# Block-diagonal keys written by DMA, and the causal selection of four heads in two GpSimd instructions

**Profiler page.** The page is one execution under the profiler, slowest core; times in us unless marked ns, Lnnn a source line. Parts: engine busy times, 40 slices in busy tenths (PEclk is TensorE's granted clock), DMA queues, the critical chain, the costliest instruction groups (busy, mean ns, idle before and its releaser), DMA issues.

```text
span 941.3 us, 23514 instructions
## 1 busy us (share of the span) xinstructions
PE 793.2 (84%) x6290; PEld 590.8 (63%) x6290; DVE 783.5 (83%) x2516; ACT 589.6 (63%) x1349; POOL 551.1 (59%) x1345
## 2 busy tenths in 40 slices
PE   1799999889999989999999898999999789996470
PEld 0466766666666666666666666666667367765470
DVE  7778899899989888898999898989886688884681
ACT  1477777777777777777777677777776324341351
POOL 5266666666666566666666666666567137776424
PEclk9999999999999999999999999999999799999595
DMA  9000000000000000000000000000000281111210
GB/s 262 10 1 1 2 1 1 0 0 0 0 0 0 0 0 0 0 0 0 0 0 0 0 0 0 0 0 0 0 1 2 58 257 45 34 45 30 55 52 21
DMA packets 27521, 20.71 MB, mean 22 GB/s; under 512 B 4384, under 2 KB 22560, under 8 KB 27488
## 3 DMA queue, kind: packets, MB, share of 16 engines
q1 hardware_dynamic: 24368, 18.97, 7.0%
q0 software_dynamic: 3120, 1.35, 0.7%
HBM read 11.24 MB, written 9.08 MB: 22 GB/s over the span
## 4 chain that ended last, share of the span: by engine, by line
PE 42%; DVE 18%; issue 16%; ACT 13%; POOL 8%; DMA 1%; DVEq 0%; POOLq 0%; ACTq 0%
PE ps_o L1164 6%; PE ps_a L1140 6%; ACT k_diag L943 6%; PE ps_a L1141 5%; PE ps_w L1105 5%; POOL slot_tok L866 5%; PE ps_w L1098 5%; ACT probs L959 4%; DVE xn L512 4%; PE ps_s L1151 4%; PE ps_s L1152 3%; DVE neg_max L435 3%; PE ps_o L1169 3%; DVE at L512 2%; PE ps_b L1181 2%
## 5 line engine op out<-in xcount | busy, mean ns | idle before, releaser
L818 POOL TENSOR_SCALAR_AFFINE_SELECT probs<-probs 128x256 f32<-128x256 f32 x512 | 213.2, 416 | 258.2 <-ACT probs L959 255.0
L435 DVE TENSOR_REDUCE neg_max<-ps_a 128x2 f32<-128x512 f32 (+1 forms) x384 | 260.7, 686 | 50.1 <-PE ps_a L1141 44.0
L959 ACT ACTIVATE probs<-ps_s 128x384 f32<-128x384 f32 x512 | 245.1, 494 | 69.9 <-PE ps_s L1152 63.9
L1141 PE MATMUL ps_a<-k_diag,qT_max 128*128 128x512 f32 x384 | 224.9, 586 | 0.0
L1151 PE MATMUL ps_s<-qT,k_diag 128*128 128x256 f32 x512 | 181.4, 354 | 6.3 <-ACT probs L959 6.2
L1140 PE MATMUL ps_a<-mask_sb,eye_b 128*128 128x512 bf16 x384 | 150.3, 391 | 8.8 <-ACT qT_max L951 5.2
L821 POOL TENSOR_SCALAR_AFFINE_SELECT probs<-probs 128x128 f32<-128x128 f32 x512 | 149.2, 291 | 0.0
L1152 PE MATMUL ps_s<-qT,k_diag 128*128 128x256 f32 x512 | 143.3, 280 | 0.0
L1151 PEld LDWEIGHTS ps_s<-qT,k_diag 128*128 128x128 f32 x512 | 97.4, 190 | 36.2 <-ACT probs L959 20.6
L1105 PE MATMUL ps_w<-eye_r,aug 128*128 128x128 f32 x768 | 93.0, 252 | 19.7 <-ACT k_diag L943 8.1
L1152 PEld LDWEIGHTS ps_s<-qT,k_diag 128*128 128x128 f32 x512 | 97.3, 190 | 17.3
(11 more groups left out here) (156 smaller groups left out, 1480.3 us busy)
## 6 DMA issues: line engine op xcount, KB each, us to landing
x_dram<-x_sb SPq DMA_DIRECT2D x1, 4096.0 KB, 16.8
out_x<-fin SPq DMA_DIRECT2D x16, 256.0 KB
w_sb<-in_w SPq DMA_DIRECT2D x8, 256.0 KB, 4.2
slot_tok<-lot_tok,lot_slot POOLq DMA_INDIRECT x64
mask_f<-in_masks SPq DMA_DIRECT2D x1, 512.0 KB, 3.7
ow_sb<-in_ow SPq DMA_DIRECT2D x2, 256.0 KB, 4.4
b_sb<-in_b SPq DMA_DIRECT2D x1, 512.0 KB, 4.2
x_sb<-in_x SPq DMA_DIRECT2D x1, 384.0 KB, 3.3
```

Of the source, the lines that this page charges most:

```text
L435: v.tensor_reduce(o, i, AX.X, ALU.max, negate=True).then_inc(max_done, 1)
L818: gp.affine_select(out=d, in_=d, compare_op=ALU.is_ge, fill=zero, base=0, pattern=[[0, 2], [1, P]], channel_multiplier=-1)
L959: s.activation(probs[j % NPB][:], ps_s[j % 2][:, P:4 * P], ACT.Exp, scale=SM_SCALE).then_inc(exp_done, 1)
L1141: mm(bank, q, keys, start=False, stop=True).then_inc(sa_done, 1)
```

**Timings so far.**

| what | before |
|---|---|
| median of three runs | 944.39 us |
| profiled execution, its own time | 942.99 us |
| its span in the profile | 941.3 us |
| PE busy | 793.2 us (84%) |
| VectorE (DVE) busy | 783.5 us (83%) |
| ScalarE (ACT) busy | 589.6 us (63%) |
| GpSimd (POOL) busy | 551.1 us (59%) |
| 300 to 500 us: PE, DVE, ACT, POOL busy | 180.8, 180.0, 147.0, 124.5 us |
| PE's waits for DVE at L1203, nine steps | 12.6 us |

**Task.**

```python
# per sequence: h = layernorm(x); q, k = rotary(h @ Wq.T), rotary(h @ Wk.T); v = h @ Wv.T
scores = einsum('bhqd,bhkd->bhqk', q, k) * 8 ** -0.5
mask = (j > i) | (j < i - 127)              # i: query, j: key
attn = softmax(where(mask, -inf, scores))
out = einsum('bhqk,bhkd->bhqd', attn, v)    # joined over heads
x = x + layernorm(out @ Wo.T + bo)
# then the router picks one of 8 experts (160 places each), others take a shared layer;
# x = x + layernorm(that)
```

**Modification.** The keys of one half are now copied from PSUM to a new tile `kT` by one ScalarE instruction, and SyncE issues four DMAs, one for each block of 32 partitions, that write them into `k_diag`. The query transposes wait for the copy, and the row maxima's matmuls for the DMAs. The probabilities of four heads share one tile, and GpSimd selects in them with two instructions after the fourth exponential. The load of the rest of x moves from SyncE to ScalarE.

```diff
+        kT = [sb(f"kT{i}", [P, 2, T], F32R, held=phase1) for i in range(2)]
-        probs = [sb(f"probs{i}", [P, 3 * P], held=phase1) for i in range(NPB)]
+        probs = [sb(f"probs{i}", [P, HG, 3 * P], held=phase1) for i in range(2)]
...
# SyncE
-            sp.dma_start(xs[:, first:, :], xt[:, first:, :]).then_inc(x_rest, 16)
+            def spread_k(b, par, half):
+                sp.wait_ge(kT_ready, 2 * b + half + 1)
+                for c in range(HG):
+                    q = slice(32 * c, 32 * c + 32)
+                    sp.dma_start(k_diag[par][q, 2 * half:2 * half + 2, c, :].bitcast(F32),
+                                 kT[half][q].bitcast(F32)).then_inc(spread[half], 16)
+            with sp.Fori(0, B // 2) as k:
+                for par in range(2):
+                    for half in range(2):
+                        spread_k(k * 2 + par, par, half)
...
# VectorE
-                    if f2 and k == 2:
-                        spread_k(n + 1, 1 - par, 1, (3,))
-                if f1:
-                    spread_k(n + 2, par, 0, (2, 3))
...
# GpSimd
-            def causal(b, j):
-                pool.wait_ge(exp_done, J + 1)
+            def causal(b, g):
+                pool.wait_ge(exp_done, NH * b + HG * g + HG)
...
-                                 pattern=[[0, 2], [1, P]], channel_multiplier=-1)
+                                 pattern=[[0, HG], [0, 2], [1, P]], channel_multiplier=-1)
-                                 pattern=[[-1, P]], channel_multiplier=1).then_inc(sel_done, 1)
+                                 pattern=[[0, HG], [-1, P]], channel_multiplier=1).then_inc(sel_done, 1)
...
-                    if has(n):
-                        causal(n, j)
+                    if has(n) and j % HG == HG - 1:
+                        causal(n, j // HG)
...
# ScalarE
-            def spread_k(b, par, half, c, last_c):
+            def evict_k(b, half):
                 act.wait_ge(kt_done, 2 * b + half + 1)
...
+                wait(act, spread[half], 16 * HG * b)
+                s.copy(kT[half][:], ps_w[:, half].rearrange("p (g t) -> p g t", t=T)).then_inc(kT_ready, 1)
...
+            act.dma_start(x_sb[:].rearrange("p (n d) -> p n d", d=D)[:, first:, :],
+                          x.rearrange("(n p) d -> p n d", p=P)[:, first:, :]).then_inc(x_rest, 16)
...
# PE
-                    pe.wait_ge(kdiag_act, 2 * b + half + 1)
-                    pe.wait_ge(kdiag_dve, 2 * b + half + 1)
+                    pe.wait_ge(kT_ready, 2 * b + half + 1)
...
                 if u in (0, 6):
                     pe.wait_ge(qtmax_ready, 2 * b + 1 + u // 6)
+                    pe.wait_ge(spread[u // 6], 16 * HG * (b + 1))
...
-                pe.wait_ge(sel_done, NH * b + HG * g + HG)
+                pe.wait_ge(sel_done, G * b + g + 1)
```

More of the change, by code:

```diff
@@ L274, in layer_kernel @@
         kt_done = sem("kt_done")
-        kdiag_act = sem("kdiag_act")
-        kdiag_dve = sem("kdiag_dve")
+        kT_ready = sem("kT_ready")
+        spread = [sem(f"spread{i}") for i in range(2)]
         qt_done = sem("qt_done")
@@ L414, in rotary @@
                                 ALU.mult).then_inc(rope_parts, 1)
[L416 to L423, removed]
             def row_max(b, u):
@@ L808, in keep_v @@
                 gp.tensor_copy(v_aug[par][:, :, :, 0:DH], v_raw[:]).then_inc(vaug_ready, 1)
-            def causal(b, j):
-                J = NH * b + j
-                pool.wait_ge(exp_done, J + 1)
+            def causal(b, g):
+                pool.wait_ge(exp_done, NH * b + HG * g + HG)
                 settle(pool, pool_passed)
-                pr = probs[j % NPB]
-                d = pr[:, 0:2 * P].rearrange("p (a q) -> p a q", a=2)
+                pr = probs[g % 2]
+                d = pr[:, :, 0:2 * P].rearrange("p h (a q) -> p h a q", a=2)
                 gp.affine_select(out=d, in_=d, compare_op=ALU.is_ge, fill=zero, base=0,
-                                 pattern=[[0, 2], [1, P]], channel_multiplier=-1)
-                e = pr[:, 2 * P:3 * P]
+                                 pattern=[[0, HG], [0, 2], [1, P]], channel_multiplier=-1)
+                e = pr[:, :, 2 * P:3 * P]
                 gp.affine_select(out=e, in_=e, compare_op=ALU.is_ge, fill=zero, base=-1,
-                                 pattern=[[-1, P]], channel_multiplier=1).then_inc(sel_done, 1)
+                                 pattern=[[0, HG], [-1, P]], channel_multiplier=1).then_inc(sel_done, 1)
             def keep_xn2T(b):
@@ L958, in exps @@
                     wait(act, pv_done, G * b + j // HG + 1 - NPB // HG)
-                s.activation(probs[j % NPB][:], ps_s[j % 2][:, P:4 * P], ACT.Exp,
+                s.activation(probs[j // HG % 2][:, j % HG], ps_s[j % 2][:, P:4 * P], ACT.Exp,
                              scale=SM_SCALE).then_inc(exp_done, 1)
@@ L988, in step @@
                     if f2 and j == 1:
-                        spread_k(n + 1, 1 - par, 1, 0, 2)
+                        evict_k(n + 1, 1)
                     if b2 and j == 1:
@@ L993, in step @@
                         evict_xnT(n + 2)
[L994 to L997, removed]
                     if f2 and j == 3:
@@ L1016, in step @@
                     if f1 and j == 13:
-                        spread_k(n + 2, par, 0, 0, 1)
+                        evict_k(n + 2, 0)
                     if has(n) and j == 13:
                         evict_oT(n, 2)
-                    if f1 and j == 13:
-                        spread_k(n + 2, par, 0, 1, 1)
                     if f1 and j == 15:
@@ L1031, in step @@
                         hidden_relu(i, i)
+            first = 3 * TT
+            act.dma_start(x_sb[:].rearrange("p (n d) -> p n d", d=D)[:, first:, :],
+                          x.rearrange("(n p) d -> p n d", p=P)[:, first:, :]).then_inc(x_rest, 16)
             steady(act, step)
@@ L1163, in values @@
                     q = slice(32 * c, 32 * c + 32)
-                    mm(ps_o[q, 0:T], v_aug[par][:, 0, j, :], probs[j % NPB][:, P:3 * P], start=True,
+                    mm(ps_o[q, 0:T], v_aug[par][:, 0, j, :], probs[g % 2][:, c, P:3 * P], start=True,
                        stop=False, tile_position=(0, 32 * c))
@@ L1168, in values @@
                     q = slice(32 * c, 32 * c + 32)
-                    last = mm(ps_o[q, P:T], v_aug[par][:, 1, j, :], probs[j % NPB][:, 0:P], start=False,
+                    last = mm(ps_o[q, P:T], v_aug[par][:, 1, j, :], probs[g % 2][:, c, 0:P], start=False,
                               stop=True, tile_position=(0, 32 * c))
```

**Predicted.** PE and VectorE, both 90% busy, together hold the 22.05 us attention step; 31 us over 31 steps, 0 to 10 us for selection and a few us either way at the start gave 973 us, range 944 to 1000 us.

**After the run.** Change in run time: +9.7%.

The changed kernel takes 1033.98 us, the median of four runs (1031.77 to 1041.03), beside 944.19 us for the kernel before. The ratio is 1.0969, with a 95% interval of 1.0924 to 1.1015: slower by 90 us.

What follows compares the result with a forecast made beforehand.

Steps and rivals of the forecast that it cites:

- the first of these terms: Attention steps: moving the keys to DMA makes each step 1.0 us longer, 31 us over 31 steps.
- the second: GpSimd's selection in the attention: it starts after the fourth exponential, values come about 1.1 us later, costing 0 to 10 us.
- the keys' new path: Half 0's keys, transposes to first read: copy, semaphores, issues and DMA flight take 5.3 us where 3.6 us were available.
- a faster end: Attention: SBUF transfers land in 1.5 us, keys arrive in time, about 920 us; chance of over 0.2% faster 0.14.
- PE's wait of 1.4 us for VectorE: PE's one long wait in an attention step, at line 1203; VectorE's relief of 2.1 us would remove it if keys arrive early.
- The length of that path: Half 0's keys: copy about 0.6 us, semaphores 0.3, three issues at about 0.47, fourth DMA's flight 3.0; 5.3 us in all.
- the 1.7 us by which the forecast had it late: PE reaches the first row maximum about 1.7 us late each attention step, waiting for half 0's keys.
- the one copy that VectorE no longer does: Between first row maximum and the output addition PE waits for: one VectorE copy fewer, saving 0.7 us a step.
- The path's part of the sum: Attention step: 1.7 us late at the first row maximum less 0.7 us off VectorE, 1.0 us a step, 31 us over 31.
- The selection of four heads in two instructions: GpSimd in the attention: four heads take 1.8 us instead of 2.8, but start after the fourth exponential; costs 0 to 10 us.
- The start: The kernel's start, before the steady attention steps: may differ by a few us either way.

**Why the direction was right and the time too low.**

The forecast was 973 us (944 to 1000); the kernel takes 1034 us against 944 us before. The main cause of the loss is the fall of TensorE's clock after PE's new idle time: with eight dummy matmuls in PE's wait for the keys, and nothing else altered, the changed kernel takes 991.6 us, so the lower clock is worth 42 of the 90 us. The forecast had no term for it. The other 48 us are 20 for the keys by DMA at the full clock and 27 for the selection of four heads beside them. Without the fall of the clock the time would have lain within the range, but partly by luck: the first of these terms was forecast too high (31 us) and the second too low (0 to 10 us).

- The forecast said that the keys' new path (ScalarE's copy, three DMA issues, the fourth DMA's flight) ends after PE wants them: right. PE waits 1.94 us in a step for the DMA. With DMAs only for the second half of the keys, where 7.8 us lie between their transposes and their use, and with the selection by head, the wait is gone and the kernel takes 925.9 us, below the one before. The forecast named a faster end, about 920 us at 0.8 us a step, for keys that arrive in time. Here it is 0.80 us a step, but by another way: only one of VectorE's three copies is gone, and PE's wait of 1.4 us for VectorE, which the forecast took away in that case, is still there.

- The length of that path, forecast at 5.3 us, measured 4.85 us: the issues of transfers within SBUF follow each other every 0.64 us and not every 0.47, but the last one lands 2.05 us after its issue and not 3.0 us, which had been read from a load from HBM. PE came to the wait earlier than forecast (2.9 us after the transposes instead of 3.6); its next transposes, which waited 0.21 us for a copy of the keys before, no longer wait. So PE idled longer than the 1.7 us by which the forecast had it late, but the first row maximum came later by only 1.1 us (7.01 us after the output addition, with PE kept busy, instead of 5.93).

- The forecast took off 0.7 us a step for the one copy that VectorE no longer does between the first row maximum and the next output addition: measured so, 16.11 to 15.41 us, in the run with the keys by DMA alone and PE kept busy. The path's part of the sum, 1.7 - 0.7 = 1.0 us a step and 31 us in all, was in truth 1.1 - 0.7 = 0.4 us a step; that kernel takes 964.2 us, 20 us above the one before, of which the steps make 12.

- The clock, the step that failed: the forecast's sum took PE's idle time as lost time and nothing more, and priced all of PE's later matmuls at their durations before. In the changed kernel the pair of row-maximum matmuls that takes 0.39 and 0.58 us takes 0.65 and 0.99 us a microsecond after the wait, the granted clock is 0.50 for about 3.4 us, and a step's second part, from the first row maximum to the next output addition, takes 17.50 us instead of the 15.97 us with PE kept busy. Two of 25 steps kept the full clock and took 23.07 us, the others took 24.3 us or more. The Trainium skill, TensorE: Matmul & The Clock Gate, Part 1, says that PE's array clock has a high and a low level, 2.4 and 1.2 GHz, chosen by how busy PE has been; by that rule the traces agree, both in the fall to 0.50 and in its absence when the wait is filled.

- The selection of four heads in two instructions, forecast at 0 to 10 us in all: with the keys copied as before, the kernel takes 953.6 us, 10 us more than before and none of it in the steady steps. But beside the DMAs it costs 27 us (964.2 to 991.6 us at full clock), a size that the forecast did not allow. The step's second part grows from 15.41 to 15.97 us with it, which makes some 18 us over 31 steps; the rest lies outside the steady steps.

- How the selection does that: the small VectorE instructions at lines 99 and 102 of the normalisation last until the GpSimd instruction under which they start is over. With the keys by DMA and PE kept busy, the mean of the one at line 99, of which a step has three, is 192 ns with the selection by head and 434 ns with that of four heads; it is 155 ns with the selection of four heads alone, where it falls at other moments. VectorE's busy time rises from 17.8 to 18.5 us a step between the two kernels whose PE is kept busy (158.4 of 200 us at 22.42, 160.9 of 200 at 23.00). The Trainium skill, SBUF — State Buffer, SBUF: two separate sides, says that VectorE and GpSimd share a pair of ports to SBUF under an exclusive lock that is held for a whole instruction, and that a VectorE instruction with two inputs in SBUF wants it too while the GpSimd instruction reads SBUF. The trace agrees at line 99, which ends with the GpSimd instruction (401.94 and 401.93); the VectorE instruction before it, which has one input in PSUM, starts under the same GpSimd instruction and takes 0.29 us. Behind the longer instructions a row maximum comes late (it starts 5.85 us after the step's first one instead of 4.68), and PE waits some 0.4 us for it in each step, a wait that the selection by head does not have; for the selection itself only PE's weight loads wait, 0.3 us in each step. That these added times are what lengthens the step was read from the traces and not tested by a run of its own.

- The start, forecast as a few us either way: the first row maximum's matmul starts at 34.02 us instead of 27.89, 6.1 us late. The constants' arrival lets PE start at 19.25 us instead of 15.03, since the load of the rest of x, now issued first by ScalarE, runs beside them (one 64 KB constant needs 7.9 us to land instead of 3.0), and the first keys' DMAs add a wait of 3.46 us. Two runs agree with that: with the selection of four heads alone, where SyncE loads the rest of x as before, PE starts at 15.03 us, and with only the second half of the keys by DMA, where ScalarE loads it, at 20.32 us. How much of that reaches the end was not tried.

**What to carry to other kernels.**

A path that grows by a microsecond can cost more than that microsecond where it leaves PE idle: look at the granted clock and at the durations of the same matmul before and after the gap, not only at the length of the wait. Copies moved to DMA pay only where the consumer is further away than the copy, the issues and the last flight together; here 3.6 us was too near for 4.85 us, and 7.8 us was enough. Fewer, longer GpSimd instructions save GpSimd's time, but VectorE instructions such as those at lines 99 and 102 last until they are over, so the same work in eight short pieces was cheaper here, by 27 us beside the DMAs.

**What the runs showed of the hardware.**

- With an idle stretch of TensorE of 1.9 to 2.0 us in each step of 24 us, the granted clock fell to 0.50, for about 3.4 us in the step shown. It did so in most steps, but not in all: the step from 241.34 us, with a wait of 2.02 us, kept 1.00. In the kernel before, whose longest wait in a steady step is 1.42 us, the clock is 1.00 over 100 to 650 us. Matmuls whose results are thrown away kept the clock full and made the kernel faster by 42 and 46 us.
- SyncE issued a 64 KB transfer within SBUF every 0.64 us, and it landed 2.0 us after its issue began in the median, 2.05 us in the step shown; a load of the same size from HBM was issued in 0.43 us and landed after 3.0 us.
- The selection of four heads costs GpSimd 1.12 and 0.63 us for 1024 and 512 elements per partition.
